# The order of ScalarE's three steps per tile in the second mixture of experts

## Chip, cores and metric

The kernel runs on one NeuronCore of a Trainium2 chip. The metric is the device time of one execution in microseconds (us); "before" and "after" are compared by their medians. The profiled execution is one execution more, with its own time.

## What is computed

Two layers act on 16 sequences of 128 tokens with 256 features each: attention to a context, a mixture of 32 small experts with a shared expert, attention to the context with a mask, and a mixture of 8 large experts. Only the last one is touched. It is this part of the reference (E = 8, K = 2, D = 256, H = 1024):

```python
xn = (x - mu) * jax.lax.rsqrt(var + EPS) * gamma + beta
logits = jnp.einsum('btd,ed->bte', xn, router_w)
probs = jax.nn.softmax(logits / TEMP, axis=-1)
w, idx = jax.lax.top_k(probs, K)
wdense = jnp.sum(jax.nn.one_hot(idx, E, dtype=w.dtype) * w[..., None], axis=-2)
h = jax.nn.silu(jnp.einsum('btd,edf->betf', xn, W1))
y = jnp.einsum('betf,efd->betd', h, W2)
out = jnp.einsum('bte,betd->btd', wdense, y)
return out + res
```

Everything is float32. The kernel computes each expert only for the tokens that chose it.

## The kernel before, in words

The program is written engine by engine. Each engine has its own list of instructions, which it works off in the order written; between engines there are only semaphores. An instruction that waits holds up all that stands behind it on its engine. Nothing reorders the work, so the order within each loop below is the one that the code writes out.

The stages follow one another: attention 0, experts 0, attention 1, experts 1, and a final gather. Before experts 1 the tokens have been scattered into one list per expert, and tables on the chip say for each tile of 128 rows where its rows and its expert's weights lie. The loop of experts 1 runs once per tile, and the profiled execution had 36 tiles. The hidden 1024 features of a tile are split into half 0 and half 1 (k = 0 and 1).

For tile t the steps are these.

- **load** (SP, line 340): the 128 rows of the tile come into `gat`. **up_weights** (SP, line 347): each half of the first weight matrix comes in two transfers of 256 KB into `w1h[k]`, once the tile before has used that half.
- **rows** on PE (line 928): two transposes of the tile's rows into PSUM bank 0; they raise `ehT_mm1`. **rows** on ACT (function `copy`, line 489): the copy of that bank to `ein1`, which raises `ehT_c1`. The trace calls `ein1` attnT, since it lies in that tile's place.
- **up** on PE (line 934): half k of the hidden features, into bank 2 or 3; it raises `eg_mm1_k`. **silu** on ACT (line 621): from that bank into half k of `act1T`, which the trace calls probsT; it raises `silu1_k`.
- **down** on PE (line 1142): the product of half k with the second weight matrix, summed over both halves in bank 6; it raises `ey_mm1_k`. DVE then copies bank 6 (line 901, `y_c1`), and SP stores it (line 362).

`ein1` and the two halves of `act1T` exist once. So the copy of tile t + 2 waits until up of tile t + 1 has read `ein1` in both halves, and silu of tile t + 1 waits until down of tile t has read that half.

In one pass of the loop PE does up(t+1, 0), down(t, 0), up(t+1, 1), rows(t+2), down(t, 1). At the top of each pass it waits for the copy of the rows that up will read:

```python
pe.wait_ge(sem("ehT_c1"), t + 2)
up(t + 1, 0)
```

On ACT one pass holds silu(t+1, 0), silu(t+1, 1) and rows(t+2), in that order. The first tile's steps and rows(1) stand ahead of the loop.

Of the kernel before, what the change touches and what calls it, by code (L numbers as in the profile page):

```python
# [77 lines left out]
def build(nc, a, out):  # L78
    ctx = ExitStack()
    with ctx:  # L80
# [13 lines left out]
        def sem(name):  # L94
            if name not in made:
                made[name] = ctx.enter_context(nc.semaphore(name))
            return made[name]

        def wait(eng, name, value):

            if not (isinstance(value, int) and value <= 0):
                eng.wait_ge(sem(name), value)
# [147 lines left out]
        def tails(eng, kind, l, half):  # L250

            eng.wait_ge(sem(f"tails{l}"), 1)
            with eng.Fori(half * EN[l] // 8, (half + 1) * EN[l] // 8) as e:
                for r in load_values(kind, tail[l], e * 4, 4, EN[l] * CAP):
                    eng.dma_start(lists[l][bass.ds(r, P), :], zeros[:]).then_inc(sem(f"tail_out{l}"), 16)  # L255
# [231 lines left out]
        def _(act):  # L487
            def copy(dst, src):
                return act.activation(dst, src, ACT.Copy)  # L489
# [118 lines left out]
            def experts1():  # L608
                tails(act, mybir.EngineType.Activation, 1, 1)
                act.wait_ge(sem("tables1"), 1)  # L610
                n = act.value_load(rounds[1][0:1, 0:1], min_val=1, max_val=ROUNDS[1])

                def rows(t):
                    act.wait_ge(sem("ehT_mm1"), t + 1)
                    wait(act, "eg_mm1_1", t)
                    copy(ein1, ps[0][:, 0:D]).then_inc(sem("ehT_c1"), 1)

                def silu(t, k):
                    act.wait_ge(sem(f"eg_mm1_{k}"), t + 1)
                    wait(act, f"ey_mm1_{k}", t)  # L620
                    act.activation(act1T[:, k * 512:(k + 1) * 512], ps[2 + k][:], ACT.Silu).then_inc(sem(f"silu1_{k}"), 1)  # L621

                rows(0)
                silu(0, 0)
                silu(0, 1)
                rows(1)
                with act.Fori(0, n) as t:
                    silu(t + 1, 0)
                    silu(t + 1, 1)
                    rows(t + 2)  # L630

            attention(0)
            experts0()
            attention(1)
            experts1()


# [594 lines left out]
```

## Time and profile before

| | us |
|---|---|
| median of 3 runs (lowest, highest) | 1417.64 (1417.12, 1431.0) |
| profiled execution, its own time | 1422.03 |
| its span, first to last instruction | 1420.3 |
| PE busy in the span | 1200.0 (84%) |
| ACT busy | 584.4 (41%) |
| DVE busy | 531.1 (37%) |
| POOL busy | 429.4 (30%) |

The shares are means over stages with different limits. The loop of experts 1 lies between 1055 and 1368 us of the span. Ahead of it, from 1040 us, stand its tables and first loads; behind it, to the end, the gather of the results.

### The profile page before, as it was taken

To read this page: it belongs to the slowest core of one execution; us is meant where nothing else is said; L and a number is where in the kernel's file an instruction comes from. 1 tells how busy PE (TensorE), PEld (TensorE's weight loads), DVE (VectorE), ACT (ScalarE), POOL (GpSimd) and SP (SyncE) were. 2 spreads that over 40 slices of the span, in tenths; PEclk is the share of its full clock that TensorE was granted. 3 is DMA by queue.
4 is the path that set the end of the run, shared out by engine and by line. 5 is a ranking of instruction groups with operands and counts; after the bars stand their busy time and mean duration, and the time that the engine had idled before them with its cause. 6 is when DMAs were issued, how large, how long until landed. Compare 5 with 4: busy or idle time off the path is not lost.

```text
span 1420.3 us, 25439 instructions
## 1 busy us (share of the span) xinstructions
PE 1200.0 (84%) x6796; PEld 995.7 (70%) x6797; DVE 531.1 (37%) x1848; ACT 584.4 (41%) x1584; POOL 429.4 (30%) x538
## 2 busy tenths in 40 slices
PE   4999999997299999993899999999558888888840
PEld 3777787775188888882687877787447777777740
DVE  1247766766322222220346666676620000000003
ACT  1456555652044444441777777776211111111110
POOL 1015555545300000005646777752400000000026
PEclk9789999997599999996899999997569999999985
DMA  5253333332545444443423333321044444444444
GB/s 206 78 183 121 108 113 119 117 109 72 186 136 153 155 155 155 150 153 92 130 86 84 107 111 99 93 82 53 22 150 149 148 148 150 153 154 148 148 134 139
DMA packets 119664, 179.25 MB, mean 126 GB/s; under 512 B 16192, under 2 KB 84800, under 8 KB 119232
## 3 DMA queue, kind: packets, MB, share of 16 engines
q1 hardware_dynamic: 101376, 134.11, 30.0%
q0 software_dynamic: 15360, 41.96, 9.4%
q10 hardware_dynamic: 2880, 2.62, 0.6%
q8 instruction: 20, 0.33, 0.1%
q14 instruction: 28, 0.23, 0.1%
HBM read 121.36 MB, written 57.28 MB: 126 GB/s over the span
## 4 chain that ended last, share of the span: by engine, by line
PE 75%; POOL 7%; issue 6%; ACT 5%; DMA 3%; SPq 2%; DVE 1%; POOLq 1%; ACTq 1%; DVEq 0%
PE ps L934 31%; PE ps L1142 9%; PE ps L977 9%; PE ps L965 7%; PE ps L928 7%; PE ps L1059 5%; PE ps L1116 4%; PE ps L985 4%; POOL lists L400 2%; POOL arena L413 2%; ACT arena L570 2%; POOL gat L407 1%; ACT attnT L489 1%; SPq L255 1%; ACT probs L489 1%
## 5 line engine op out<-in xcount | busy, mean ns | idle before, releaser
L934 PE MATMUL ps<-attnT,arena 128*128 128x128 f32 x1184 | 149.4, 280 | 45.7 <-ACT attnT L489 44.0
L934 PEld LDWEIGHTS ps<-attnT,arena 128*128 128x128 f32 x1184 | 143.2, 195 | 61.2 <-issue 58.1
L391 POOL TENSOR_TENSOR ypos<-yrow,zeros 128x8 uint32<-128x8 uint32 (+1 forms) x17 | 3.7, 217 | 601.0 <-DMA ys<-qT 333.0
L621 ACT ACTIVATE probsT<-ps 128x512 f32<-128x512 f32 x74 | 44.2, 597 | 266.7 <-PE ps L1142 260.8
L489 ACT ACTIVATE probsT<-ps 128x512 f32<-128x512 f32 x200 | 120.3, 601 | 76.0 <-PE ps L985 38.5
L965 PEld LDWEIGHTS ps<-vv,probsT 128*128 128x128 f32 x1024 | 133.3, 202 | 21.3 <-issue 20.2
L934 PE MATMUL ps<-arena,gat 128*128 x584 | 141.5, 386 | 0.0
L965 PE MATMUL ps<-vv,probsT 128*128 128x17 f32 x1024 | 136.3, 269 | 0.1
L1142 PE MATMUL ps<-arena,probsT 128*128 x576 | 136.2, 379 | 0.0
L901 DVE COPY qT<-ps 128x256 f32<-128x256 f32 x36 | 15.3, 425 | 309.9 <-PE ps L1142 309.9
L934 PEld LDWEIGHTS ps<-arena,gat 128*128 128x128 f32 x584 | 106.2, 192 | 12.3
L1142 PEld LDWEIGHTS ps<-arena,probsT 128*128 128x128 f32 x576 | 103.9, 190 | 11.1
L497 ACT ACTIVATE probs<-ps,negmax 128x128 f32<-128x128 f32 x256 | 73.0, 372 | 59.0 <-DVE negmax L768 58.8
L387 POOL TENSOR_TENSOR rstd<-vare,con 128x1 f32<-128x1 f32 x80 | 46.1, 576 | 163.8 <-DVE vare L659 163.1
L400 POOL DMA_INDIRECT lists<-rows,gpos x80 | 78.9, 987 | 39.8 <-issue 39.8
L985 PE MATMUL ps<-con,probs 128*128 128x128 f32 x512 | 86.2, 295 | 4.9 <-ACT probsT L489 4.9
L497 ACT ACTIVATE probs<-probs,negmax 128x128 f32<-128x128 f32 x256 | 82.5, 411 | 5.4 <-DVE negmax L768 4.7
L928 PE MATMUL ps<-con,gat 128*128 128x128 f32 x372 | 60.4, 278 | 19.4 <-DMA gat<-lists 19.4
L977 PE MATMUL ps<-kT,qT 32*128 32x256 f32 x256 | 74.1, 431 | 2.1 <-ACT qT L536 2.1
L985 PEld LDWEIGHTS ps<-con,probs 128*128 128x128 f32 x512 | 67.5, 161 | 11.4 <-issue 10.8
L400 POOL DMA_INDIRECT lists<-arena,gpos x64 | 63.1, 986 | 28.1 <-issue 27.8
L407 POOL DMA_INDIRECT arena<-ys,ypos x64 | 61.3, 958 | 27.0 <-issue 27.0
(206 smaller groups left out, 2099.2 us busy)
## 6 DMA issues: line engine op xcount, KB each, us to landing
arena<-in_w SPq DMA_DIRECT2D x152, 256.0 KB, 2.8
gat<-lists SPq DMA_DIRECT2D x191, 128.0 KB, 2.1
ys<-probsT SPq DMA_DIRECT2D x72, 256.0 KB, 2.2
arena<-in_we SPq DMA_DIRECT2D x16, 768.0 KB, 4.4
arena<-in_w SPq DMA_DIRECT2D x16, 512.0 KB
ys<-zeros SPq DMA_DIRECT2D x39, 128.0 KB, 2.2
ys<-qT SPq DMA_DIRECT2D x36, 128.0 KB, 2.4
ctxk<-in_ctx SPq DMA_DIRECT2D x32, 128.0 KB, 2.1
```

Source lines behind the costliest of these rows:

```text
L400: pool.indirect_dma_start(out=lists[l], out_offset=bass.IndirectOffsetOnAxis(ap=gpos[:, k:k + 1], axis=0), in_=hs[l][odd], in_offset=None) ...
L407: pool.indirect_dma_start(out=gat0[odd][:, k, :], out_offset=None, in_=ys[0], in_offset=bass.IndirectOffsetOnAxis(ap=ypos[:, odd * 8 + k:o ...
L489: return act.activation(dst, src, ACT.Copy)
L497: x = act.activation(probs[:, hd, :], src, ACT.Exp, bias=negmax[:, hd:hd + 1])
L928: mm = pe.transpose(dst[:, c * P:(c + 1) * P], src[:, c * P:(c + 1) * P], ident)
L934: mm = pe.matmul(dst, lhs(c), rhs(c), start=c == 0, stop=c == KC - 1)
L965: mm = pe.matmul(AV[:, hd * VW:(hd + 1) * VW], probsT[:, g % 2, n, :], vv[:, hd, :], start=True, stop=True)
L977: mm = pe.matmul(SC[g % 2][:, m * D:(m + 1) * D], qt[r:r + 2 * DK, m, :], kt[r:r + 2 * DK, m, :, :], start=True, stop=True)
L985: mm = pe.transpose(PT[:, n * P:(n + 1) * P], probs[:, g * HG + n, :], ident)
L1059: mm = pe.matmul(QK[:, 0:D], diag[:, k, :], gat0[odd][:, k, :], start=k == 0, stop=k == TOP0 - 1)
L1116: mm = pe.matmul(ps[6 + j][:, k * D:(k + 1) * D], act0T[j][:, k * P:(k + 1) * P], arena[:, bass.ds(at[k] + KC * 2 * I0, D)], start=True, s ...
L1142: mm = pe.matmul(ps[6][:, 0:D], act1T[:, f * P:(f + 1) * P], arena[:, bass.ds(at + W2AT + f * D, D)], start=f == 0, stop=f == FC - 1)
```

## The change

Two lines of the ACT list change places. In a pass of the loop ACT now does silu(t+1, 0), rows(t+2), silu(t+1, 1). The steps ahead of the loop keep their order. No instruction is added or taken away, and no semaphore, wait value, buffer or transfer is changed.

```diff
@@ -626,8 +626,8 @@
                 rows(1)
                 with act.Fori(0, n) as t:
                     silu(t + 1, 0)
+                    rows(t + 2)
                     silu(t + 1, 1)
-                    rows(t + 2)
```

The first list is ACT's, in the loop of experts 1, before and after. L621 is silu (ps2 is the bank of half 0, ps3 of half 1), and L489 is the copy of the transposed rows from bank 0 to `ein1`, here attnT. The names in brackets are the semaphores waited for.

```order
 L102 REGISTER_ALU [waits eg_mm1_0]
 L621 ACTIVATE probsT<-ps2 128x512 [waits ey_mm1_0]
-L621 ACTIVATE probsT<-ps3 128x512 [waits ey_mm1_1,eg_mm1_1]
 L614 REGISTER_ALU
 L489 ACTIVATE attnT<-ps0 128x256 [waits eg_mm1_1,ehT_mm1]
+L621 ACTIVATE probsT<-ps3 128x512 [waits ey_mm1_1,eg_mm1_1]
 L627 REGISTER_ALU
```

The silu of half 1, which waits for down of half 1 (`ey_mm1_1`), moved behind the copy, which waits for up of half 1 and for the transposes.

The second list is PE's at the top of a pass of the same loop, the same before and after: up of half 0 (L934 into ps2) and the start of down of half 0.

```order
L1153 REGISTER_ALU
L1132 ISA [waits ehT_c1]
L934 MATMUL ps2<-attnT,arena 128x128 [waits silu1_0,w1h_in0]
L934 MATMUL ps2<-attnT,arena 128x128 x7
L1142 ISA [waits silu1_0,y_c1]
```

Nothing moved here: the wait for the copy (`ehT_c1`) still opens the pass.

The third list is PE's further down in the same pass, also the same before and after: up of half 1 (L934 into ps3), the transposes into bank 0 (L928) and the first product of down of half 1 (L1142 into ps6).

```order
L934 MATMUL ps3<-attnT,arena 128x128 [waits silu1_1,w1h_in1]
L934 MATMUL ps3<-attnT,arena 128x128 x7
L1127 ISA
L928 MATMUL ps0<-con,gat 128x128 [waits ehT_c1,hin1]
L928 MATMUL ps0<-con,gat 128x128
L1142 ISA [waits silu1_1]
L1142 MATMUL ps6<-arena,probsT 128x256
```

Nothing moved here either: the transposes, for which the copy on ACT waits, stand ahead of down of half 1, for which the silu waits.

## Rows read from the trace of the kernel before

**Rows 1.** The page: the span, and the chain's shares by engine.

```profile
span 1420.3 us, 25439 instructions
...
PE 75%; POOL 7%; issue 6%; ACT 5%; DMA 3%; SPq 2%; DVE 1%; POOLq 1%; ACTq 1%; DVEq 0%
```

**Rows 2.** Windows of 10 us in experts 0, attention 1 and experts 1.

```profile
core 0: us, PE busy (x) PEld busy (x) DVE busy (x) ACT busy (x) POOL busy (x), PEclk, DMA share, GB/s
560.00:570.00 10.00, 9.92 (x56) 8.59 (x55) 2.42 (x6) 4.23 (x9) 0.00 (x0) 1.00 0.50 151
700.00:710.00 10.00, 10.00 (x50) 8.53 (x49) 1.99 (x4) 5.70 (x18) 5.55 (x7) 0.67 0.34 95
...
1200.00:1210.00 10.00, 8.77 (x60) 7.95 (x59) 0.42 (x1) 1.47 (x3) 0.00 (x0) 1.00 0.42 131
```

**Rows 3.** The chain of waits through one pass of the loop (start, us, what).

```profile
1203.56 2.02 PE ps L934 x16
1205.59 1.73 PE ps L1142 x8
1207.32 1.78 PE ps L934 x16
1209.10 0.22 PE ps L928 x2
1209.32 1.74 PE ps L1142 x8
...
1212.02 0.26 issue
```

**Rows 4.** The timeline of the same pass: start, us, engine and line.

```profile
1205.77 0.89 SPq L347 DMA_DIRECT2D arena<-in_w  x2
...
1207.15 1.95 PE L934 MATMUL ps<-attnT,arena 128*128 128x128 f32 x16
1207.35 0.60 ACT L621 ACTIVATE probsT<-ps 128x512 f32<-128x512 f32 x1 [4.05 <-PE ps L1142]
...
1209.49 0.34 SPq L340 DMA_DIRECT2D gat<-lists  x1
1210.32 0.88 SPq L347 DMA_DIRECT2D arena<-in_w  x2
1211.14 0.60 ACT L621 ACTIVATE probsT<-ps 128x512 f32<-128x512 f32 x1 [3.19 <-PE ps L1142]
1211.18 0.42 DVE L901 COPY qT<-ps 128x256 f32<-128x256 f32 x1 [8.29 <-PE ps L1142]
1211.64 0.38 ACT L489 ACTIVATE attnT<-ps 128x256 f32<-128x256 f32 x1
1211.77 0.36 SPq L362 DMA_DIRECT2D ys<-qT  x1
...
1212.28 2.02 PE L934 MATMUL ps<-attnT,arena 128*128 128x128 f32 x16 [1.23 <-ACT attnT L489]
```

**Rows 5.** PE's waits, 1055 to 1368 us, then 1060 to 1362: total, times, longest.

```profile
PE ps L934 <- ACT attnT L489: 44.0, 36, 1.2
...
PE ps L934 <- ACT attnT L489: 43.1, 35, 1.2
```

**Rows 6.** Waits of SP's queue, 1060 to 1366 us.

```profile
SPq L340 <- PE ps L928: 79.2, 35, 2.3
SPq L347 <- PE ps L934: 46.5, 35, 1.5
SPq L362 <- DVE qT L901: 11.4, 35, 0.3
```

**Rows 7.** Transfers of line 347 from issue to landing, 1060 to 1366 us.

```profile
DMA to landing us min/median/max: 2.6/2.8/2.9
```

**Rows 8.** The same ahead of the loop, 1043 to 1056 us.

```profile
DMA to landing us min/median/max: 2.7/2.8/3.7
```

**Rows 9.** ACT's groups by line, 1045 to 1375 us: count, busy us, mean ns, idle.

```profile
L621 ACT ACT_TABLE_LOAD x1 | 1.3, 1283 | 0.0
```

## Prediction

> **What bounds the kernel now.** I began with the page. Its chain of work that ended last lies on PE for 75% of the span and on ACT for only 5% [rows 1], so the question is where ACT stands on the chain at all. The edit touches one loop, so I went to that stage and read the chain through one pass of it [rows 3]. The reader is to see five pieces of PE work end to end: up of half 0 (2.02 us), down of half 0 (1.73), up of half 1 (1.78), two transposes (0.22) and down of half 1 (1.74). Together that is 7.49 us, and PE is done at 1209.32 + 1.74 = 1211.06. The next pass begins at 1212.28 [rows 4]. Between the two, 1.22 us belong to no matmul. The pass takes 1212.28 - 1203.56 = 8.72 us.
>
> The timeline says what fills the gap [rows 4]. Silu of half 1 starts at 1211.14, released by L1142, that is by down of half 1; it can't start sooner, since it overwrites what down reads. It runs 0.60 us. The copy of the next rows starts at 1211.64 behind it on ACT (the two overlap by 0.10) and runs 0.38 us, to 1212.02; 0.26 us later PE starts [rows 3]. Yet the copy itself needs only the transposes, which end at 1209.10 + 0.22 = 1209.32. SP waits for the same transposes, and its row load goes out at 1209.49 [rows 4], so their signal was through by then. The copy thus stood some 2.1 us behind a silu that had nothing to do with it.
>
> The waits give the total [rows 5]: PE waits for this copy 36 times, 44.0 us, in the stage; without the first pass it is 35 times and 43.1 us, so 1.23 each. The first wait, 0.9 us, is for the copy that stands ahead of the loop, whose order is not changed.
>
> **What the change removes.** The copy now has only silu of half 0 in front of it on ACT. That one starts at 1207.35 and takes 0.60 us [rows 4], so ACT is free at 1207.95, and the copy runs from about 1209.4 to 1209.8. PE is busy with down until 1211.06: the signal comes about 1.0 us ahead of need after the 0.26 us of issue. The wait at the top of the pass goes in 35 passes: 35 x 1.23 = 43.1 us.
>
> There is a second, smaller term. After the stall the first up takes 2.02 us on the chain, while the second, equal in shape and count, takes 1.78, because it follows other matmuls directly and its first weights load under them [rows 3]. Without the stall the first should look like the second: 2.02 - 1.78 = 0.24 us, times 35 = 8.4 us. Its bounds are 0 and 8.4. I take the whole, since the row of the second up is the same work without a stall. The pass then takes 1.78 + 1.73 + 1.78 + 0.22 + 1.74 = 7.25 us. Both terms: 51.5 us.
>
> **What the change delays, and who waits for that.** Silu of half 1 stands behind the copy now. It still starts when down ends, at 1211.14, since the copy is over by then; it loses nothing. Its result is wanted by up of half 1 of the next pass (bank 3 must be free) 3.5 us into that pass, at about 1214.1 by the sum below, and it is there at 1211.74. Cover: 2.4 us. If the copy were late, only then would this silu be late with it.
>
> No instruction is added. Of the queues, SP's is the one that meets a shorter pass.
>
> - Store of the result: DVE copies at 1211.18, released by down, and SP stores at 1211.77 [rows 4]. Both keep their distance from the end of down. Down of the next pass wants bank 6 back 1.78 us into the pass, against a copy that ends 1211.60 - 1211.06 = 0.54 into it. Nothing.
> - Half 0 of the weights: SP waits for up of half 0 for 46.5/35 = 1.33 us each pass [rows 6]. Up ends 1.46 us sooner, so this wait vanishes and the issue comes 0.13 us late against PE. The second transfer goes out at 1205.77 + 0.54 = 1206.31 and lands 2.8 us later [rows 7], at 1209.1; PE wants it at 1211.06 - 0.26 = 1210.8. Cover 1.7 us, less 0.13. The next wait of SP, for the transposes, has 79.2/35 = 2.26 us of slack [rows 6], so the lateness isn't carried on. Nothing.
> - Half 1 of the weights is the tightest. Its second transfer goes out at 1210.32 + 0.53 = 1210.85 and lands at 1213.65 by the median of 2.8, at 1213.75 by the longest of 2.9 [rows 7]. Its up has two pieces of the pass in front of it, 1.78 + 1.73 = 3.51 us, and its first matmul starts 0.17 us ahead of the end of the piece before (1207.15 against 1207.32): 1211.06 + 3.51 - 0.17 = 1214.40, less 0.26 for the issue 1214.14. The cover is 0.49 us, 0.39 at the longest. Nothing, but this is the term that can fail. Its upper bound comes from the crowded loads ahead of the loop, where one transfer took 3.7 us [rows 8]: then PE stalls 1210.85 + 3.7 - 1214.14 = 0.41 us each pass. A gain below nothing has no reason here.
>
> **The sum.** The profiled execution took 1422.03 us, with 1.7 outside its span; less 51.5 it would take 1370.5. It lies 4.4 above the median of the runs, and the loop is the same work in both, so I take the 51.5 us from the median: 1417.64 - 51.5 = **1366.2 us**, 3.6% less.
>
> **One rule against the change.** In the whole stage there is one table load on ACT, 1.28 us ahead of the loop [rows 9], and none where a silu follows a copy, which happened once per tile before. The page "ScalarE: Activation LUTs" of the Trainium skill says in "Rules for kernel authors" to group functions by table set and finish one set before switching; the edit puts a copy between two silus, against that grouping. The same page says in "Table sets: the hidden batching unit" that copy comes along in every set, and by that the rule has nothing to bite on here; the missing loads of the trace agree.
>
> **The rivals.**
> 1. *A table load comes back between silu and copy.* The copy would start 1.28 us later, at about 1210.73, end at 1211.11, and PE would start at 1211.37 in place of 1212.28: 0.91 x 35 = 31.9 us, 1385.7 us. Against it: 36 silus followed a copy without one, and the listing of the changed program has none in the loop.
> 2. *The weights of half 1 land too late.* The pass would be bound by SP's chain from the transposes to the landing. At 3.7 us: 51.5 - 35 x 0.41 = 37.1, 1380.5 us. For it: bytes per us rise by a fifth in the shorter pass, and the cover is only 0.5 us. Against it: in 1060 to 1366 us the longest of 140 took 2.9 [rows 7], and the store and the half-1 transfers keep their places against each other.
> 3. *The change doesn't do what it says.* If PE waited at the top for something else that comes as late as the copy (its table read or branch, the half-0 weights), the time would stay 1417.6. Against it: the weights are there at 1209.1, and in experts 0, a loop with table reads too, PE is busy 9.92 of 10 us across its branches [rows 2].
> 4. *Slower: the granted clock drops when PE has no pause.* In the loop it is 1.00, the 2.4 GHz level, with PE 8.77 of 10 us busy; in attention 1 there is a stretch with PE 10.00 busy and 0.67 granted [rows 2]. At 0.67 the pass takes 7.25/0.67 = 10.82 us: 2.10 x 35 = 73.5 us more, 1491 us. It decides from a mean of 7.25/8.72 = 0.83 down. Against it: experts 0 holds 1.00 at 9.92 busy, and it is the nearer case, a loop of the same engines with the same kinds of matmul.
>
> **How the numbers follow.** The full gain 0.85; late weights 0.08; a table load 0.02; no effect 0.03; a lower clock 0.02. The likeliest gives 1366.2. Without the second term it would be 1417.64 - 43.1 = 1374.5, and part of the second rival lies between that and 1380; below, a few us of scatter among runs (1417.12 to 1431.0 before). The range is 1360 to 1378. One per cent, 14 us, is about what a measurement of this kernel can tell from no change. Faster by more: the first three cases, 0.95. Within it: no effect, 0.03. Slower: 0.02.
>
> **What would show it.** In the profile after, the wait of L934 for ACT attnT in the stage should fall from 44.0 us to about 0.9, the first pass alone. The pass should be 7.25 us, both ups alike at 1.78. The copy should start about 0.1 us behind the transposes, and silu of half 1 should run under the next up. SP's wait at L347 for half 0 should go to almost nothing, and PE should be 9.9 of 10 us busy with the clock at 1.00. I am wrong if L934 then waits for arena<-in_w, if a table load shows in the loop, or if the clock falls below 1.00 there.

## Result, and the profile after

Faster: 1376.88 us median of 4 runs (1372.12 to 1381.7) against 1418.8 us of 4 runs before (1417.12 to 1431.0), ratio 0.9677 (95% interval 0.9613 to 0.974). That is 41.9 us less, where 51.5 were forecast; the time lies inside the range of 1360 to 1378. With more runs side by side the difference came nearer to the forecast (below: 48.9 and 49.1 us). Runs more than 1.5% above the fastest of the same kernel are left out of the medians and ratios here and below. A ratio is worked out from the runs and need not be that of the two medians.

The profiled execution after took 1380.95 us, with a span of 1379.0. The wait that was the ground of the forecast is PE's for the copy. This is its row after, for the stretch from 1055 to 1330 us (total, times, longest):

```profile
PE ps L934 <- ACT attnT L489: 1.0, 1, 1.0
```

Of 36 waits and 44.0 us [rows 5] one is left, that of the first pass. The chain through one pass after (start, us, what):

```profile
1203.13 1.78 PE ps L934 x16
1204.91 1.73 PE ps L1142 x8
1206.64 1.78 PE ps L934 x16
1208.43 0.22 PE ps L928 x2
1208.65 1.73 PE ps L1142 x8
```

Nothing but PE is on it: the next pass begins at 1208.65 + 1.73 = 1210.38, so a pass takes 7.25 us in place of 8.72 [rows 3, 4]. The first up, 2.02 us before, is as short as the second.

The timeline of the same pass shows where the three ACT steps now stand, and SP's issues beside them:

```profile
1205.32 0.89 SPq L347 DMA_DIRECT2D arena<-in_w  x2
...
1206.68 0.60 ACT L621 ACTIVATE probsT<-ps 128x512 f32<-128x512 f32 x1 [2.86 <-PE ps L1142]
...
1208.68 0.38 ACT L489 ACTIVATE attnT<-ps 128x256 f32<-128x256 f32 x1 [1.41 <-PE ps L928]
1208.82 0.34 SPq L340 DMA_DIRECT2D gat<-lists  x1
1209.65 0.88 SPq L347 DMA_DIRECT2D arena<-in_w  x2
...
1210.21 1.95 PE L934 MATMUL ps<-attnT,arena 128*128 128x128 f32 x16
1210.47 0.60 ACT L621 ACTIVATE probsT<-ps 128x512 f32<-128x512 f32 x1 [1.41 <-PE ps L1142]
1210.50 0.42 DVE L901 COPY qT<-ps 128x256 f32<-128x256 f32 x1 [6.82 <-PE ps L1142]
1211.10 0.35 SPq L362 DMA_DIRECT2D ys<-qT  x1
```

The copy (L489) starts at 1208.68, right behind the transposes (1208.43 + 0.22 = 1208.65), and ends at 1209.06, while PE is in down of half 1. The silu of half 1 starts at 1210.47, under the next up.

A window of 10 us in the loop after, to set beside the one before [rows 2]:

```profile
core 0: us, PE busy (x) PEld busy (x) DVE busy (x) ACT busy (x) POOL busy (x), PEclk, DMA share, GB/s
1200.00:1210.00 10.00, 10.00 (x71) 9.41 (x70) 0.43 (x1) 1.99 (x5) 0.00 (x0) 1.00 0.52 167
```

PE is busy throughout and the granted clock is 1.00, as it is over all 35 passes (1072 to 1326 us). SP's waits after, from 1065 to 1326 us:

```profile
SPq L340 <- PE ps L928: 76.1, 36, 2.3
SPq L362 <- DVE qT L901: 11.4, 35, 0.3
SPq L347 <- PE ps L934: 0.5, 1, 0.5
```

SP hardly waits any more for the up of half 0 (46.5 us before, [rows 6]): it comes to that issue late. The landing times of line 347 in the same stretch:

```profile
DMA to landing us min/median/max: 2.6/2.8/3.3
```

The longest grew from 2.9 [rows 7] to 3.3 us, with no wait of PE's matmuls for weights in these 35 passes. It came in the pass shown, in the second transfer of half 1: out at 1209.65 + 0.53 = 1210.18, landed at about 1213.5. That is just when the weight load (PEld) of the up that reads it began:

```profile
1213.51 1.97 PEld L934 LDWEIGHTS ps<-attnT,arena 128*128 128x128 f32 x16
```

Of table loads the whole stage still has the one of [rows 9]; here is ACT from 1055 to 1330 us (busy us, mean ns, idle):

```profile
L621 ACT ACT_TABLE_LOAD x1 | 1.3, 1283 | 0.0
```

It stands ahead of the loop as before. So a copy between two silus cost no load in either trace. The page "ScalarE: Activation LUTs" of the Trainium skill says in "Table sets: the hidden batching unit" that copy is in every set; the one load among 74 silus and 38 copies agrees.

So the loop gave what was forecast, and the rest of the program is where 10 us went. First and last copy of the result (line 901) mark 35 passes, in the trace before and in the one after:

```profile
L901 DVE COPY qT<-ps x36: 423/425/426, 1063.0 to 1368.0; 128x256 f32<-128x256 f32 x36
```

```profile
L901 DVE COPY qT<-ps x36: 423/424/426, 1072.8 to 1326.4; 128x256 f32<-128x256 f32 x36
```

The 35 passes took 305.0 us before and 253.6 after, 51.4 less. But the first of them came 9.8 us later after. The change doesn't touch what runs ahead of it.

### The profile page after: what moved, and what is told of

Read it like the earlier page. It is cut to its first block, busy times and chain, and to the rows that moved or that the text cites. A ratio compares the mean times of both kernels' runs of the same rounds, so it can differ in the third digit from the quotient of the medians.

```text
span 1379.0 us, 25439 instructions
## 1 busy us (share of the span) xinstructions
PE 1200.6 (87%) x6796; PEld 1002.6 (73%) x6797; DVE 533.1 (39%) x1848; ACT 587.4 (43%) x1584; POOL 429.0 (31%) x538
## 4 chain that ended last, share of the span: by engine, by line
PE 77%; POOL 6%; ACT 5%; issue 4%; SPq 3%; DMA 3%; DVE 1%; POOLq 1%; ACTq 0%; DVEq 0%
PE ps L934 32%; PE ps L1142 9%; PE ps L977 9%; PE ps L928 7%; PE ps L965 7%; PE ps L1059 6%; PE ps L1116 5%; PE ps L985 4%; POOL arena L413 2%; ACT arena L570 2%; POOL lists L400 2%; SPq L302 1%; ACT probs L489 1%; SPq L255 1%; ACT probsT L489 1%
## 5 line engine op out<-in xcount | busy, mean ns | idle before, releaser
L489 ACT ACTIVATE probsT<-ps 128x512 f32<-128x512 f32 x200 | 120.2, 601 | 79.2 <-PE ps L985 41.6
L934 PEld LDWEIGHTS ps<-attnT,arena 128*128 128x128 f32 x1184 | 146.2, 195 | 6.9 <-issue 1.9
L934 PE MATMUL ps<-attnT,arena 128*128 128x128 f32 x1184 | 147.0, 278 | 2.5 <-DMA arena<-in_w 1.5
L934 PE MATMUL ps<-arena,gat 128*128 x584 | 140.6, 384 | 0.0
L1142 PE MATMUL ps<-arena,probsT 128*128 x576 | 136.2, 379 | 0.0
L934 PEld LDWEIGHTS ps<-arena,gat 128*128 128x128 f32 x584 | 105.7, 191 | 12.3
L621 ACT ACTIVATE probsT<-ps 128x512 f32<-128x512 f32 x74 | 44.2, 597 | 160.5 <-PE ps L1142 154.6
L1142 PEld LDWEIGHTS ps<-arena,probsT 128*128 128x128 f32 x576 | 103.9, 190 | 11.1
L928 PE MATMUL ps<-con,gat 128*128 128x128 f32 x372 | 60.2, 277 | 19.6 <-DMA gat<-lists 19.6
```

The lines of the kernel that those rows point to most:

```text
L928: mm = pe.transpose(dst[:, c * P:(c + 1) * P], src[:, c * P:(c + 1) * P], ident)
L934: mm = pe.matmul(dst, lhs(c), rhs(c), start=c == 0, stop=c == KC - 1)
L1142: mm = pe.matmul(ps[6][:, 0:D], act1T[:, f * P:(f + 1) * P], arena[:, bass.ds(at + W2AT + f * D, D)], start=f == 0, stop=f == FC - 1)
```

## Experiments

Theory: ACT works its list in order, so the copy was late only because a silu stood ahead of it that waits for down; now PE alone sets the pass, with 7.25 us, and the 10 us ahead of the loop are scatter. Rivals: the change costs something ahead of the loop; or the gain comes from something else than the moment of the copy.

### The kernel before, once more

No edit.

> The kernel before, unchanged, profiled once more. Theory (the gain in the loop is 51.5 us, and what the medians show less was scatter ahead of the loop): the loop again takes some 8.72 us a pass, while its start, 1055.4 us in the first profile, moves by several us. Rival (the change costs some 10 us in the stages ahead): the loop starts within 2 us of 1055.4 again.

Measured: the median of 11 runs is 1427.88 us (1417.08 to 1436.45), ratio to 16 other runs of the same kernel 1.0035 (0.9993 to 1.0077). A pass took (1373.3 - 1068.3)/35 = 8.71 us, and the first copy of the result came at 1068.3, 5.3 us later than in the first profile:

```profile
L901 DVE COPY qT<-ps x36: 423/424/425, 1068.3 to 1373.3; 128x256 f32<-128x256 f32 x36
```

The start of the loop moves by 5 us with no change at all, more than the rival's 2 us.

### The changed kernel, once more, and again

No edit.

> The changed kernel, unchanged, profiled once more. Theory: 7.25 us a pass again, the end of the loop some 261 us behind its start, and a start that need not be 1065.2; with more runs the ratio goes towards 1 - 51.5/1418 = 0.964. Rival: the start stays near 1065 and the ratio near 0.970.

> The changed kernel once more, for more runs beside the kernel before on the same chip, and one more profile. Theory: 7.25 us a pass; a difference of medians of 51 us within some 5 us; a start of the loop anywhere from 1055 to 1066 us. Rival (a cost ahead of the loop): a difference near 42 us again.

Measured: 1372.87 us (5 runs, 1365.79 to 1382.56) beside 1421.78 of 16 runs before, ratio 0.9658 (0.9605 to 0.9711); then 1375.73 (6 runs) beside 1424.87 of 15, ratio 0.9629 (0.9581 to 0.9676). The differences are 48.9 and 49.1 us. In both profiles the 35 passes take 253.6 us:

```profile
L901 DVE COPY qT<-ps x36: 423/425/425, 1069.8 to 1323.4; 128x256 f32<-128x256 f32 x36
```

```profile
L901 DVE COPY qT<-ps x36: 424/425/426, 1069.2 to 1322.7; 128x256 f32<-128x256 f32 x36
```

The expected ratio of 0.964 lies in both intervals. The first copy of the result comes 3 to 4 us sooner than in the first profile after, but still 6 to 7 later than in the first before. So these profiles alone don't refute a cost ahead of the loop; the runs taken together do, below.

### The copy on VectorE, with ACT's old order

```diff
                     silu(t + 1, 0)
                     silu(t + 1, 1)
-                    rows(t + 2)
...
                 with dve.Fori(0, n) as t:
+                    dve.wait_ge(sem("ehT_mm1"), t + 3)
+                    dve.wait_ge(sem("eg_mm1_1"), t + 2)
+                    dve.tensor_copy(ein1, ps[0][:, 0:D]).then_inc(sem("ehT_c1"), 1)
                     dve.wait_ge(sem("ey_mm1_1"), t + 1)
```

> The order of before on ACT, silu of half 0 and silu of half 1, but the copy of the rows is taken off ACT: VectorE does it, ahead of its copy of the result. Theory (the copy was late only because it stood in ACT's list behind a silu that waits for down): 7.25 us a pass as with the change, no wait of L934 for the copy, 1418.8 - 51.5 = about 1367 us and the same as the changed kernel within 1%. Rival (it matters that the silu of half 1 comes later, or that ACT does the two in this order): less than half of the gain.

Measured: 1378.5 us (6 runs), ratio 0.9689 (0.964 to 0.9739), beside the changed kernel's 0.9658 measured with it. The 35 passes took 1325.7 - 1072.1 = 253.6 us, and PE's matmuls had no wait in them. The timeline of one pass (line numbers are shifted by 2 on PE):

```profile
1207.53 0.38 PE L930 MATMUL ps<-con,gat 128*128 128x128 f32 x2
...
1208.04 0.42 DVE L900 COPY attnT<-ps 128x256 f32<-128x256 f32 x1 [5.09 <-PE ps L930]
...
1209.74 0.60 ACT L621 ACTIVATE probsT<-ps 128x512 f32<-128x512 f32 x1 [3.19 <-PE ps L1144]
```

Here the copy comes right behind the transposes (L930), on another engine, and the silu of half 1 is released by down at its end, as in both kernels. The loop is the same to 0.1 us, so neither ACT as the copying engine nor the order of its instructions matters in itself. What matters is that the copy is not queued behind the silu.

### The copy delayed again, by four and by two dummies

```diff
+                    act.wait_ge(sem("ehT_mm1"), t + 3)
+                    spare = [kT[:].rearrange("p c n t -> p (c n t)")] + [gat[:, s:s + 2, :].rearrange("p t d -> p (t d)") for s in (1, 3, 5)]
+                    for dst in spare[:4]:
+                        copy(dst, con[:, C_LOW:C_LOW + 1].to_broadcast([P, HG * P]))
                     rows(t + 2)
                     silu(t + 1, 1)
```

> The changed order, with four dummy copies of 512 columns on ACT ahead of the copy of the rows, behind a wait for the transposes. Nothing else depends on them. They are worth some 4 x 0.53 = 2.1 us of delay for the copy. Theory (only the moment of the copy's signal counts, and it has 1.05 us of cover): a stall of about 1.1 us a pass, with 0.24 for the refill some 1.3, so 35 x 1.3 = 46 us on the changed kernel, nearly all of the gain back. Rival (the gain comes from silu of half 1 standing last, whatever the copy does): the gain stays.

Measured with four: 1419.04 us (9 runs), ratio 0.9974 (0.9927 to 1.0021); the 35 passes take 1363.0 - 1065.3 = 297.7 us, 8.51 each, 1.26 more than with the change, where 1.3 was expected. PE's waits from 1070 to 1360 us, and the end of one pass:

```profile
PE ps L938 <- ACT attnT L489: 34.8, 34, 1.1
```

```profile
1208.12 0.63 ACT L489 ACTIVATE kT<-con 128x512 f32<-128x512 f32 x1 [1.41 <-PE ps L932]
...
1210.21 0.36 ACT L489 ACTIVATE attnT<-ps 128x256 f32<-128x256 f32 x1
```

The first dummy starts at the transposes' signal (1208.12), the copy 2.09 us behind it, and PE waits 34.8/34 = 1.02 us per pass. So the cover, the time by which the copy's signal comes ahead of need, is 1.07 us in the changed kernel. The trace after has 1210.38 - 0.26 - 1209.06 = 1.06 for it. The order is that of the changed kernel, and nearly all of the gain is gone.

> As the run with four dummy copies, with two: some 1.05 us of delay. With four, the copy started 2.09 us behind the transposes' signal and PE waited 1.02 us, which puts the cover at 1.07. Theory: two fit just under the cover, a stall of 0 to 0.1 us a pass, 7.25 to 7.5 us a pass, at most 9 us on the changed kernel. Rival (each us on ACT ahead of the copy costs in proportion, without a threshold): half of what four cost, 0.63 us a pass, 22 us.

Measured with two (`spare[:2]`): 1382.75 us (4 runs), ratio 0.9691 (0.9633 to 0.9748); the 35 passes take 1316.4 - 1054.8 = 261.6 us, 7.47 each. No wait of PE's matmuls for the copy is left in the loop but the first. One pass:

```profile
1202.56 0.63 ACT L489 ACTIVATE kT<-con 128x512 f32<-128x512 f32 x1 [1.41 <-PE ps L932]
...
1203.61 0.36 ACT L489 ACTIVATE attnT<-ps 128x256 f32<-128x256 f32 x1
1204.20 1.86 PEld L938 LDWEIGHTS ps<-attnT,arena 128*128 128x128 f32 x16 [0.36 <-issue]
1204.24 2.02 PE L938 MATMUL ps<-attnT,arena 128*128 128x128 f32 x16
```

The copy was delayed by 1.05 us, just the cover. PE shows no idle time ahead of its matmuls, yet the weight load sits idle for 0.36 us and the up is back at 2.02 us: the pass is 0.23 us longer by the refill alone. That is within what was expected from a threshold and far from the 0.63 of a cost in proportion.

### The weights of half 1 later, and sooner

Both with the changed order on ACT; only SP's list differs.

```diff
                         load(t + 3)
-                        up_weights(t + 2, 1)
                         row = sp.snap(t * P)
                         sp.wait_ge(sem("y_c1"), t + 1)
                         sp.dma_start(ys[1][bass.ds(row, P), :], yo1).then_inc(sem("y_st1"), 16)
+                        up_weights(t + 2, 1)
```

> The changed order, but SP issues the store of the result ahead of the half-1 weights. The weights then wait for the copy of the result: the first goes out some 1.6 us behind the end of down, the second at 2.1, landing at 4.95, where PE wants them 3.1 us behind it. Theory (the pass is now PE's own 7.25 us and the half-1 weights have 0.5 us of cover, the thinnest of all): a wait of L934 for arena<-in_w of about 1.9 us a pass, 9.2 us a pass, some 68 us on the changed kernel, slower than before the change. Rival (the half-1 weights have slack of 2 us or more): the time of the changed kernel.

Measured: 1437.0 us (10 runs), ratio to the kernel before 1.0096 (1.0057 to 1.0135), 61.3 us over the changed kernel measured with it. The 35 passes take 1373.4 - 1059.8 = 313.6 us, 8.96 each, 1.71 more than with the change. The wait in the stage, 52.2/36 = 1.45 us a pass, and one pass:

```profile
PE ps L934 <- DMA arena<-in_w: 52.2, 36, 1.6
```

```profile
1201.10 1.89 PE L1142 MATMUL ps<-arena,probsT 128*128 x8
...
1202.83 1.95 PE L934 MATMUL ps<-attnT,arena 128*128 128x128 f32 x16
...
1203.71 0.36 SPq L361 DMA_DIRECT2D ys<-qT  x1
...
1204.56 2.69 SPq L347 DMA_DIRECT2D arena<-in_w  x4
...
1207.94 1.27 PE L934 MATMUL ps<-attnT,arena 128*128 128x128 f32 x9 [1.44 <-DMA arena<-in_w]
```

The store goes out at 1203.71 and the weights behind it at 1204.56. Up of half 1 starts at 1207.94, where 3.51 us behind up of half 0 would be 1202.83 + 3.51 = 1206.34: 1.60 us late, 1.44 of it shown as idle. The expectation had 1.9. It put the landing 4.95 us behind the end of down (1201.10 + 1.89 = 1202.99) and took 0.26 more for the issue, while the first matmul started 1207.94 - 1202.99 = 4.95 us behind it. The place and the sign were right. The first of the two transfers goes out 1.57 us behind the end of down, where it went out 0.73 us ahead of it in the changed kernel (1209.65 against 1210.38): 2.3 us of delay turn the gain into a loss of 1%.

```diff
-                        load(t + 3)
                         up_weights(t + 2, 1)
+                        load(t + 3)
```

> The changed order, but SP issues the half-1 weights ahead of the load of the next rows, some 0.8 us sooner. Theory (nothing but PE bounds the pass): 7.25 us a pass, no change within 1%. Rival (the half-1 weights still cost PE something each pass that the waits don't name): a shorter pass.

Measured: 1372.88 us (6 runs), ratio 0.9608 (0.9553 to 0.9662), beside 0.9629 of the changed kernel measured with it; the intervals overlap widely. The 35 passes take 1330.8 - 1077.2 = 253.6 us. Sooner weights bring nothing: PE is the bound.

### What the ten profiles and all runs say of the rest

Each median, less the 35 passes of its kernel's own profile, leaves the rest of the program:

| kernel | median us | 35 passes | rest |
|---|---|---|---|
| before, first 4 runs | 1418.8 | 305.0 | 1113.8 |
| before, 16 runs | 1421.78 | 305.0 | 1116.8 |
| before, 15 runs | 1424.87 | 305.0 | 1119.9 |
| before, once more, 11 runs | 1427.88 | 305.0 | 1122.9 |
| changed, first | 1376.88 | 253.6 | 1123.3 |
| changed, second | 1372.87 | 253.6 | 1119.3 |
| changed, third | 1375.73 | 253.6 | 1122.1 |
| copy on VectorE | 1378.5 | 253.6 | 1124.9 |
| four dummies | 1419.04 | 297.7 | 1121.3 |
| two dummies | 1382.75 | 261.6 | 1121.1 |
| store first | 1437.0 | 313.6 | 1123.4 |
| weights first | 1372.88 | 253.6 | 1119.3 |

The rest is 1114 to 1125 us, whatever the loop takes, and the first two sets of runs, 1113.8 and 1123.3, lay near its two ends: that is where 10 us went. Over all these runs its mean is 1119.5 us for the kernel before (46 runs) and 1121.6 for the changed one (15 runs), with a standard deviation of 5 to 6 us. A cost of the change ahead of the loop of 10 us isn't there; one of some 2 us can't be told from scatter. The ten profiled executions scatter more, from 1106.6 (two dummies) to 1128.7 us (weights first) of span outside the 35 passes, though they run the same program ahead of the loop. The five with 253.6 us in the loop lie above the other five there, but ACT's order doesn't part them. The copy on VectorE, among the five, has the order of before; the dummies and the store first, among the others, have the changed order. Those three reach the first copy of the result at 1054.8 to 1065.3 us, the kernel before at 1063.0 and 1068.3.

## Why the prediction was right or wrong

- **The wait at the top of the pass**, 43.1 us: right. It went in 35 passes and stayed in the first. The copy on VectorE and the dummies show that the moment of the copy's signal is the cause, with a cover of 1.07 us. The prediction says that the copy needs only the transposes; it also waits for up of half 1 (`eg_mm1_1`), but PE ends that right ahead of them, so nothing hung on it.
- **The refill**, 8.4 us, taken whole between 0 and 8.4: right. The first up takes 1.78 us, and two dummies bring the 0.24 back without any wait.
- **The new pass**, 7.25 us by the sum of the pieces: measured (1326.4 - 1072.8)/35 = 7.25.
- **SP**: its wait for the up of half 0 vanished, as forecast. The lateness was put at 0.13 us. The issue stands 1205.32 - 1204.91 = 0.41 us behind the end of that up, where before it stood 1205.77 - 1205.59 = 0.18 behind: 0.23 later. The cover of 1.7 us still took it.
- **The weights of half 1** as the thinnest cover, 0.49 us: right, and close. With the usual landing of 2.8 us they are there 0.5 us ahead of their weight load in the pass shown; the one landing of 3.3 us used up all of that, and PE's matmuls still had no wait. That a longer delay costs was shown by the store ahead of them.
- **The clock and the table load**: neither rival came; 1.00 in the 35 passes and one load, ahead of the loop.
- **The absolute time missed by 10.7 us**, 1376.88 against 1366.2. The step that failed is the sum's base: the 51.5 us were taken from the 1417.64 of three runs, as if the rest of the program always took the same. With 16 and 15 runs the kernel before has 1421.78 and 1424.87; from there 51.5 less is 1370.3 and 1373.4, against 1372.87 and 1375.73. The first profile after also lay high: its loop began 9.8 us later. That 1376.88 still fell inside the range, 1.1 us from its upper end, is in part luck: that end was set for a refill that stays or for late weights, and neither came.

The traces show where the scatter arises. This is one group of products in experts 0 (ns min/median/max, then first and last start in us), before and then after:

```profile
L1116 PE MATMUL ps<-arena,sactT x144: 379/379/379, 397.3 to 636.9; 128*128 x144
```

```profile
L1116 PE MATMUL ps<-arena,sactT x144: 379/379/379, 405.2 to 644.9; 128*128 x144
```

Experts 0 takes 239.6 and 239.7 us from the first to the last, but begins 7.9 us later after. So of the 9.8 us, 7.9 arose by the end of attention 0, where no instruction differs, and 1.9 between experts 0 and the loop of experts 1. In the ten profiles this start lies between 390.2 (two dummies) and 409.5 us (weights first), while experts 0 always takes 239.6 to 239.8. The granted clock, third from the end in these windows of attention 0, before and then after, roughly goes with it:

```profile
40.00:400.00 360.00, 324.35 (x1765) 252.34 (x1764) 208.04 (x811) 168.57 (x522) 159.16 (x186) 0.87 0.36 121
```

```profile
40.00:400.00 360.00, 321.36 (x1727) 247.63 (x1727) 208.08 (x807) 164.24 (x515) 158.92 (x186) 0.84 0.36 119
```

The mean lies between the two levels (0.50 and 1.00 in these traces), 0.87 before and 0.84 after; in the same window it is 0.87 with two dummies, the earliest, and 0.82 with the weights first, the latest. From 430 to 640 us, in experts 0, all four have 0.99 to 1.00. That the clock is the cause of the later start, and what makes it fall at different places in executions of the same code, was not tried and stays open.

## What to carry to other kernels

Where one engine copies for two consumers, put first what can start first: a step that waits for late work holds up all that stands behind it in that engine's list, even when the engine is mostly idle (ACT was busy 1.47 of 10 us in this loop, [rows 2]). Such a gain is read from one pass of the chain: the gap, plus the refill of the matmuls behind it, as long as the other signals of the pass have cover enough. Take the difference from the profile, but the base from many runs, when stages ahead run at a changing clock.

## What was not expected of the hardware

- A signal that comes just in time isn't yet free: with two dummies PE shows no wait ahead of its matmuls, but the group of 16 takes 2.02 us in place of 1.78, 0.23 us per pass.
- Runs of the same program spread far: 1414.7 to 1433.64 us in 16 runs of the kernel before, 19 us, with 305.0 us for the 35 passes in both of its profiles.
- The wait for the weights was shorter than landing plus issue would have it: with the store first, the second transfer went out at 1205.10 and landed 2.80 us later, and PE started 0.04 us behind that. Between the end of the copy on ACT and PE's start there were 0.26 us [rows 3].
